# Dummy products behind the scores of three units in a third attention

### What does this kernel compute?

```python
def _L3_xattn_ref(query, key, value, qpos, kpos, Wq, bq, Wk, bk, Wv, bv, Wo, bo):
    DIM, HEADS = 128, 16
    HEAD_DIM = DIM // HEADS
    SCALE = HEAD_DIM ** (-0.5)
    q = split_heads(query @ Wq + bq)
    k = split_heads(key @ Wk + bk)
    v = split_heads(value @ Wv + bv)
    attn = jnp.einsum('bhqd,bhkd->bhqk', q, k) * SCALE
    attn = jax.nn.softmax(attn, axis=-1)
    x = jnp.einsum('bhqk,bhkd->bhqd', attn, v)
    x = x.transpose(0, 2, 1, 3).reshape(B, Nq, C)
    return x @ Wo + bo

x = x + _L3_xattn_ref(_layernorm(x, axis=-1), ctx_1024, ctx_1024, ...)
x = x + _L3_ffn_ref(_layernorm(x, axis=-1), ...)
```

### What was edited?

The second attention has two dummy products behind the scores issued in its third unit (`u` = 2) and three behind those of its fourth (`u` = 3). The change gives the third attention the same, and four more products in its second unit (`u` = 1). All go to bank 7, which the outputs first write in the unit `u` = 3, after these products. That is nine products more in all.

```diff
                     b, r = divmod(u, 2)
                     if b + 1 < NB:
                         scores(b + 1, r)
-                    if stage == "a2" and u in (2, 3):
+                    if u in (2, 3):
                         warm(7, u)
+                    if stage == "a3" and u == 1:
+                        warm(7, 4)
                     turned_scores(u)
                     if r == 0:
                         maxima(b)
```

### What does the profiler show before the change?

The page is one execution under the profiler, slowest core; times in us unless marked ns, Lnnn a source line. Parts: engine busy times, 40 slices in busy tenths (PEclk is TensorE's granted clock), DMA queues, the critical chain, the costliest instruction groups (busy, mean ns, idle before and its releaser), DMA issues.

```text
span 313.7 us, 6864 instructions; the slowest of 8 cores (307.8 to 313.7 us)
## 1 busy us (share of the span) xinstructions
PE 279.6 (89%) x2704; PEld 200.6 (64%) x2704; DVE 211.5 (67%) x556; ACT 181.8 (58%) x385; POOL 123.7 (39%) x129
## 2 busy tenths in 40 slices
PE   8988989998999979889787978899898598899994
PEld 4655656586888844356663666788784387456663
DVE  2489779777966655555628758868545764678996
ACT  2142558678888813468328978577813588055562
POOL 3241668520000030258043415669602285236553
PEclk9999999999999988798579999999999855599999
DMA  7995001504647300000000000000000000000000
GB/s 178 336 336 195 0 0 61 210 2 143 223 172 267 136 0 2 0 4 2 3 0 0 0 2 1 4 2 1 2 2 0 2 3 4 0 0 3 0 2 33
DMA packets 3656, 18.30 MB, mean 58 GB/s; under 512 B 672, under 2 KB 1185, under 8 KB 2217
## 3 DMA queue, kind: packets, MB, share of 16 engines
q1 hardware_dynamic: 3481, 17.63, 16.7%
q10 hardware_dynamic: 144, 0.25, 0.3%
HBM read 17.61 MB, written 0.26 MB: 57 GB/s over the span
## 4 chain that ended last, share of the span: by engine, by line
PE 64%; DVE 14%; ACT 14%; issue 4%; POOL 3%; POOLq 0%; DVEq 0%; ACTq 0%
PE PS L1891 7%; ACT MA L792 3%; PE PS L1963 3%; DVE MA L1150 3%; PE PS L1483 3%; PE PS L2020 2%; PE PS L2047 2%; PE PS L2043 2%; PE PS L2044 2%; PE PS L1878 2%; PE PS L1882 2%; PE PS L1529 2%; PE PS L1879 2%; PE PS L1742 2%; PE PS L1487 2%
## 5 line engine op out<-in xcount | busy, mean ns | idle before, releaser
L517 POOL TENSOR_TENSOR MA<-MA 120x1024 f16<-120x1024 f32 x12 | 26.2, 2187 | 29.6 <-ACT MA L731 29.5
L426 POOL TENSOR_TENSOR ARS<-AVE,EXPO 128x4 f32<-128x4 f32 x8 | 8.5, 1063 | 74.2 <-DVE AVE L925 74.2
L1891 PEld LDWEIGHTS PS<-W,MA 128*128 128x128 f32 x256 | 32.9, 192 | 4.4 <-ACT SET L681 0.5
L1891 PE MATMUL PS<-W,MA 128*128 128x128 f32 x256 | 33.2, 275 | 0.0
L587 ACT ACTIVATE ANT<-PS 128x256 f32<-128x256 f32 (+2 forms) x18 | 6.9, 384 | 38.4 <-PE PS L1699 15.3
L552 POOL TENSOR_TENSOR W<-W 128x256 f16<-128x256 f32 x32 | 23.3, 737 | 15.0 <-ACT W L826 15.0
L1150 DVE TENSOR_REDUCE MA<-PS 128x4 f32<-128x480 f32 x32 | 19.5, 651 | 10.2 <-PE PS L1742 10.1
L575 POOL TENSOR_TENSOR MA<-MA 128x512 f16<-128x512 f32 (+1 forms) x17 | 18.7, 1101 | 15.4 <-ACT MA L880 15.3
L754 ACT ACTIVATE MA<-PS,B1P 128x512 f32<-128x512 f32 x32 | 21.8, 682 | 5.1 <-PE PS L1891 3.6
L725 ACT ACTIVATE MA<-PS 120x1024 f32<-120x1024 f32 x16 | 16.4, 1025 | 7.5 <-PE PS L1776 7.2
L1315 DVE SCALAR_TENSOR_TENSOR W<-PS,BUS,W 128x256 f32<-128x256 f32 x32 | 14.8, 477 | 7.6 <-ACT W L817 6.9
(11 more groups left out here) (372 smaller groups left out, 855.5 us busy)
## 6 DMA issues: line engine op xcount, KB each, us to landing
AA<-in_split SPq DMA_DIRECT2D x9, 1024.0 KB, 4.9
W<-in_w SPq DMA_DIRECT2D x2, 2048.0 KB, 18.0
MA<-in_mid SPq DMA_DIRECT2D x1, 704.0 KB, 8.7
SELX<-in_select SPq DMA_DIRECT2D x1, 512.0 KB, 15.2
MA<-in_mid SPq DMA_DIRECT2D x1, 512.0 KB, 17.2
ROW<-in_rows SPq DMA_DIRECT2D x1, 449.0 KB, 9.8
EAR<-in_early SPq DMA_DIRECT2D x1, 384.0 KB, 6.0
X<-in_x SPq DMA_DIRECT2D x1, 256.0 KB, 3.7
```

The costliest lines, as they stand in the source:

```text
L517: pool.tensor_tensor(ETL[u % 3][0:S2], ET[u % 2][0:S2], ETH[u % 3][0:S2], ALU.subtract).then_inc(sem["at_etl"], 1)
L1891: last = mm(bank((4, 0)[(e - 1) % 2], N * b, N * b + N), HID[:, c, N * b:N * b + N], W2[:, e - 1, c, :], start=(c == 0 and b == 0), stop=( ...
```

### How fast was the old version?

| what | value |
|---|---|
| time, median of 3 runs | 315.29 us (315.18 to 330.93) |
| profiled execution, its own time | 315.49 us |
| span of that profile's slowest core (core 5) | 313.7 us |
| spans of the other cores | 307.8 to 312.7 us |
| mean granted TensorE clock, core 5 | 0.929 |
| TensorE busy | 279.6 us (89% of the span) |
| VectorE busy | 211.5 us (67%) |
| ScalarE busy | 181.8 us (58%) |
| GpSimd busy | 123.7 us (39%) |

### Did it help?

New time over old: 1.0095, so slower.

The kernel with the nine dummies takes 318.25 us (median; lowest 318.23) against 315.29 us; the ratio is 1.0095 with a 95% interval of 1.0066 to 1.0125. It is about 3 us slower. Ratios here count only executions in which no die of the chip was disturbed; in the last two experiments one die nearly always was, so they have no ratio and are read on cores 4 to 7, the undisturbed die.

What follows compares the result with a forecast made beforehand. Bound by a ring of TensorE, VectorE and ScalarE in the third attention; about 1.0 us plus perhaps 0.4 us back, less 0.4 to 0.7 us for dummies, leaves about 0.8 us: 314.5 us, range 312.7 to 316.3 us.

Steps and rivals of the forecast that it cites:

- the four of the second unit lie in a wait and cost almost nothing: Third attention, second unit: four dummies fall in TensorE's 1.01 us wait for a maximum and cost the end almost nothing.
- the price of the five of the third and fourth unit: Third attention: third unit's two fall partly into a wait, fourth's three, about 0.7 us, on the path; 0.4 to 0.7 us lost.
- The wait of 1.01 us: Third attention, TensorE just before the third unit: it waited 1.01 us for a maximum, then had no slack left.
- the clock stays up for two or three units more: Third attention: the dummies may hold TensorE's full clock some two or three units longer, not through the whole stage.
- a core which drops its clock takes the gain away: End of the kernel: the slowest of eight cores sets it; one dropping its clock all the same takes the gain away.
- What a held clock brings: Third attention: of ScalarE's 1.42 us idle behind TensorE about 1.0 us returns, perhaps 0.4 us more from products on the path.
- the forecast's sum: Whole kernel: about 1.0 us and perhaps 0.4 us back, 0.4 to 0.7 us to the dummies, leaving about 0.8 us.
- The named way to a slower end: Third attention: clock falls at the same place, five dummies at half clock cost about 1.9 us without slack; end at 317.2 us.
- price of 0.39 us for one dummy at half clock: Third and fourth unit of the third attention: each dummy at half clock takes some 0.39 us.

Runs made afterwards that it cites:

- the last two experiments: Against the kernel before: nine dummies of 8 columns ahead of the scores; the five full ones of third and fourth unit ahead of the scores. No time to compare.

### Why was the prediction wrong?

The prediction was 314.5 us, 0.8 us faster than before, in a range of 312.7 to 316.3 us. Measured was 318.25 us, a ratio of 1.0095.

The main cause is the place of the five dummies of the third and fourth unit, between a unit's scores and the turned scores. They stand there on TensorE's path to the exponentials, mostly at half clock, and they part two sets of products that ran in each other. With these five alone the kernel took 318.51 us, ratio 1.0104; with the four of the second unit alone 315.22 us, ratio 0.999; with all nine moved into TensorE's waits of the third unit 314.46 us, ratio 0.9977. With the five moved ahead of the scores, cores whose clock fell 10.3 to 10.5 us after the stage's first score started ScalarE's last exponential 22.5 to 22.6 us after it, instead of 23.6 us with the five behind the scores; before the change it was 21.8 us. On the core that set the end with the change as it stands, the clock was at half from 3.1 us after the stage's first score, and there the four of the second unit cost as well.

Point by point:

- That the four of the second unit lie in a wait and cost almost nothing was right at full clock, as the run with them alone shows. On the core that set the end with all nine they ran at half clock and took 1.81 us, and the second unit's exponential started 1.4 us later than on a core with the same clock where the dummies had 8 columns instead of 512 (9.4 against 8.0 us after the first score).
- The step that failed is the price of the five of the third and fourth unit: two partly in a wait, three with about 0.7 us on the path, 0.4 to 0.7 us lost in all. The wait of 1.01 us lies ahead of the third unit's scores, and the dummies come behind them; with the five alone it is still 1.01 us long. On a pair of cores with the same first score (241.9 us) and the same fall of the clock, the five alone added 3.36 us to TensorE's work there: 2.34 us of their own at half clock (0.96 and 1.38 us) and 1.02 us of lost overlap. The last exponential came 3.0 us later, and so did the end.
- The prediction had no term for the overlap. Scores and turned scores use different blocks of 32 rows of TensorE; before, they started 0.01 to 0.03 us apart and both were through in 0.62 us at half clock. With the nine dummies cut to 8 columns, at the same places, the fourth unit's two sets still took 1.32 us, 0.18 us of it the dummies' own, and the kernel took 316.5 us, ratio 1.0041. The Trainium skill, page TensorEngine Tiling (Array Packing), Key Properties, says that tiles of the array work independently and in parallel, and that changing the tiling mode drains TensorE. The trace agrees with the first: 0.62 us with overlap, 1.32 us without. It does not show a drain by itself. That the place and not the added instructions cost this time is shown on some cores only: with the dummies of 8 columns ahead of the scores, two cores were within 0.1 us of such cores before, a third was 0.6 us behind, and a fourth had no like before.
- That the clock stays up for two or three units more held on some cores only. With the nine dummies two cores lost it at 13.9 us after the first score, and three at 17.0 us after an earlier dip; two lost it at 10.3 us, as cores did before, and the slowest at 3.1 us, before any new dummy ran. That core was at half clock for 34 us, all nine dummies included (4.16 us), and set the end; its last exponential started at 27.1 us, against 23.7 us on cores that were at half clock from 3.2 us on and had dummies of 8 columns. The prediction had said that a core which drops its clock takes the gain away, but gave it no weight.
- What a held clock brings was put too high: some 1.4 us was to come back, less the dummies' 0.4 to 0.7 us. With all nine in waits, four cores kept the full clock to about 13.8 us after the stage's first score. One of them had its first score at 241.4 us, like a core before whose clock fell at 10.3 us; its last exponential came 0.3 us earlier, its end 0.3 us (312.4 against 312.7 us). Against cores before with a fall at 7.0 to 7.2 us the last exponential came 0.8 us earlier. The other four had an early dip, and one of these, with a stage of 33.2 us against the 33.1 us of the slowest core before, set the end of that execution. The kernel gained 0.9 us on the median (interval 0.1 to 1.4 us), near the 0.8 us forecast, but not by the forecast's sum: the nearness is in part luck, and how much of the 0.9 us the held clock gave is not shown.
- The named way to a slower end, the clock falling at the same place and the five at half clock, was the right one; it gave 317.2 us, and the lost overlap of about 1.0 us was missing from it. Its price of 0.39 us for one dummy at half clock was also a little low: the nine that it was read from, 3.55 us long, ran their last part at full clock, which came back before their end. Nine that ran wholly at half clock took 4.05 us, and the five took 2.34 us instead of 1.9 us.

A smaller part, on some cores, is the clock's late rise. With dummies of 8 columns at the nine places five cores began m3, the feed-forward part behind the stage, 5.9 us behind the start of the last projection instead of 5.1 us, as the clock rose at 34.3 to 34.5 us instead of 31 us after the first score, and the products between the two stages ran longer at half clock. On cores 0 and 2 with the nine it is nearly the same (5.8 us).

Not settled: why one core stayed at half clock from 3.1 us on, while others with a fall at 3.4 us had it back at 6.8 us. With dummies of 8 columns at the nine places three of eight cores stayed at half clock like it; with the four alone, the five alone, or all nine in waits no core of the profiled executions did. And with these moved ahead of the scores, a core with the early dip was still 0.6 us behind the 22.4 us of such a core before.

### What carries over to other kernels?

A dummy product that is to keep a clock up belongs into idle time: issue it ahead of the instruction that the timeline shows waiting. Issued behind that instruction it is work on the path, and dearer once the clock has fallen (here 1.03 us for four at full clock, 1.89 us at half). Before putting anything between two groups of small products, look in the timeline whether the rows of the two alternate: here such groups ran in each other, and what stood between took that away. For a program on eight cores, pair cores by where their clock fell and by when the stage began; here a core that was at half clock almost through the stage set the time.

### What did the runs show of the hardware?

Eight cores with the same program lose the clock at different places: before the change at 7.0 to 7.2 us after the stage's first score on four cores and at 10.1 to 10.3 us on the others, one of them with a dip at 3.3 us. On core 5 TensorE's longest wait in the 12 us ahead of the fall was 1.17 us. The Trainium skill, page TensorE: Matmul & The Clock Gate, section What's actually happening, says that what decides on the clock doesn't start over with a kernel. Falls at different places of one program fit that; no run here shows it by itself.

A busy TensorE was not at full clock: in the kernel with the dummies in the waits, core 7 had it busy 14.63 of 16.80 us behind the fall, and the granted clock was 0.50 throughout.

Nine products of 8 columns, 0.18 us for three, were enough to make an eight-core kernel 0.4% slower where they stood between scores and turned scores. Ahead of the scores they cost two cores no more than 0.1 us, but a third was still 0.6 us behind such a core before, so that the place is the whole of it is not shown.
